# Weight blocks of the second expert layer fetched during attention, token rows issued ahead of them, and the gated outputs added by VectorE between tiles

## The edit

In the second expert layer the weight blocks of slot tiles 0 to 2 get buffers of their own, filled by SyncE at the end of its list for the attention; the ring of six then starts with tile 3. The slot rows that can be loaded at once are issued ahead of the ring's weights. Space comes from the attention's output, kept in a ring of six head pairs in place of eight. In both layers GpSimd's wide weighting of group 0 is gone: VectorE adds group 0 in two sets of four token tiles and three of the four sets of group 1 between slot tiles, each after the slot tile that `add_after` names; the rest is added after the last one. `LOW_BEFORE` moves the low halves of the last two chunks ahead of one more token tile's two scatters.

```diff
-    def __init__(self, sizes, sets):
+    def __init__(self, sizes, sets, add_after):
         self.NG = len(sizes)
         self.GROUPS = tuple((sum(sizes[:g]), n) for g, n in enumerate(sizes))
         self.GTILES = tuple(n + NE - 1 for n in sizes)
@@ -55,10 +55,11 @@
         self.MAXN = max(sizes)
         self.MAXJ = self.MAXN // 2
         self.SETS = sets
-
-
-PLAN1 = Plan((8, 16, 8), (1, 4, 4))
-PLAN2 = Plan((8, 16, 8), (1, 4, 4))
+        self.add_after = add_after
+
+
+PLAN1 = Plan((8, 16, 8), (2, 4, 4), {(0, 0): 22, (0, 1): 26, (1, 0): 44, (1, 1): 47, (1, 2): 50})
+PLAN2 = Plan((8, 16, 8), (2, 4, 4), {(0, 0): 36, (0, 1): 40, (1, 0): 45, (1, 1): 48, (1, 2): 51})
...
+        E0 = 0 if late is None else EARLY
+
+        def block_of(m):
+
+            return late.wearly[:, m] if m < E0 else wbuf[:, (m - E0) % WRING]
+
+        def part(m, i):
+
+            return block_of(m)[:, i * half:(i + 1) * half].bitcast(F16)
+
+        def bias_of(m, f):
+
+            return block_of(m)[:, 4 * half + f:4 * half + f + 1]
+
+        def krow_of(m):
+
+            return late.kearly[:, m] if m < E0 else kbuf[:, (m - E0) % WRING]
+
+        def weights_in(eng, m):
+
+            if m < E0:
+                eng.wait_ge(late.w_early[m], 32)
+            else:
+                eng.wait_ge(w_ready[(m - E0) % WRING], 32 * ((m - E0) // WRING + 1))
...
                 def weights(m):
-                    s = m % WRING
+                    s = (m - E0) % WRING
                     if late is not None and m in GBASE:
                         sp.wait_ge(late.placed, GBASE.index(m) + 1)
                     e = sp.value_load(owner[0:1, m:m + 1], min_val=0, max_val=NE - 1)
-                    if m >= WRING:
+                    if m - E0 >= WRING:
                         sp.wait_ge(down_done, m - WRING + 1)
                     sp.dma_start(wbuf[:, s], scr["wblk"][ds(e, 1)].rearrange("a p c -> p (a c)")).then_inc(w_ready[s], 16)
                     sp.dma_start(kbuf[0:2, s], scr["krow"][ds(e, 1)].rearrange("a p d -> p (a d)")).then_inc(w_ready[s], 16)
...
                     W.keep(sp, scr)
+                if late is not None:
+                    for i in loads_at(0):
+                        load(i)
                 sp.wait_ge(k_clear, 1)
-                for m in range(WRING):
+                for m in range(E0, E0 + WRING):
                     weights(m)
-                for i in loads_at(0):
-                    load(i)
+                if late is None:
+                    for i in loads_at(0):
+                        load(i)
                 for m in range(1, N):
-                    if m + WRING - 1 < N:
+                    if E0 + WRING <= m + WRING - 1 < N:
                         weights(m + WRING - 1)
                     for i in loads_at(m):
                         load(i)
...
-                            if g == 0:
-                                sp.wait_ge(weighed, 4)
-                            else:
-                                sp.wait_ge(added[g], 2 * len(tiles) * (i + 1))
+                            sp.wait_ge(added[g], 2 * len(tiles) * (i + 1))
...
-                def weigh_outputs():
-
-                    t0, n = GROUPS[0]
-                    tiles = slice(t0, t0 + n)
-                    pool.wait_ge(gathered[0][0], 2 * n * 16)
-                    if late is not None:
-                        pool.wait_ge(late.x_done, (t0 + n) // TPC)
-                    for k in range(2):
-                        nc.gpsimd.tensor_tensor(got[:, k, tiles, :], got[:, k, tiles, :],
-                                                gate[:, k, tiles, None].broadcast_to([P, n, D]), ALU.mult).then_inc(weighed, 1)
-                    for k in range(2):
-                        pool.wait_ge(weighed, 2 + k)
-                        nc.gpsimd.tensor_tensor(X[:, tiles, :], X[:, tiles, :], got[:, k, tiles, :], ALU.add).then_inc(weighed, 1)
...
-                    if g == 0:
-                        weigh_outputs()
...
+                def add_set(g, i):
+
+                    tiles = tiles_of_set(g, i)
+                    w = len(tiles)
+                    dve.wait_ge(gathered[g][i], 2 * w * 16)
+                    if late is not None:
+                        dve.wait_ge(late.x_done, tiles[-1] // TPC + 1)
+                    for k in range(2):
+                        for r, t in enumerate(tiles):
+                            if k == 1:
+                                dve.wait_ge(added[g], 2 * w * i + r + 1)
+                            V.scalar_tensor_tensor(X[:, t, :], got[:, k, t, :], gate[:, k, t:t + 1], X[:, t, :],
+                                                   ALU.mult, ALU.add).then_inc(added[g], 1)
+
                 if late is not None:
                     side(-1)
                 for m in range(N):
                     halves(m)
                     if late is not None:
                         side(m)
-                if late is not None:
-                    dve.wait_ge(late.x_done, NCH)
-                for g in range(1, NG):
+                    for g in range(NG):
+                        for i in range(SETS[g]):
+                            if plan.add_after.get((g, i)) == m:
+                                add_set(g, i)
+                for g in range(NG):
                     for i in range(SETS[g]):
-                        tiles = tiles_of_set(g, i)
-                        w = len(tiles)
-                        dve.wait_ge(gathered[g][i], 2 * w * 16)
-                        for k in range(2):
-                            for r, t in enumerate(tiles):
-                                if k == 1:
-                                    dve.wait_ge(added[g], 2 * w * i + r + 1)
-                                V.scalar_tensor_tensor(X[:, t, :], got[:, k, t, :], gate[:, k, t:t + 1], X[:, t, :],
-                                                       ALU.mult, ALU.add).then_inc(added[g], 1)
+                        if (g, i) not in plan.add_after:
+                            add_set(g, i)
...
+OTRING = 6
+EARLY = 3
...
-LOW_BEFORE = {NCH - 2: 17, NCH - 1: 21}
+LOW_BEFORE = {NCH - 2: 16, NCH - 1: 20}
...
-        self.OTh, self.OTl = sb("OTh", [P, 2, HB // 2, S], F16), sb("OTl", [P, 2, HB // 2, S], F16)
+        self.OTh, self.OTl = sb("OTh", [P, OTRING, S], F16), sb("OTl", [P, OTRING, S], F16)
...
+        self.wearly, self.kearly = sb("wearly", [P, EARLY, WBLK]), sb("kearly", [P, EARLY, D], F16)
+        self.k_clear, self.w_early = sem("k_clear"), [sem(f"w_early{m}") for m in range(EARLY)]
...
+    def early_weights(self, sp):
+
+        sp.wait_ge(self.k_clear, 1)
+        sp.wait_ge(self.placed, 1)
+        for m in range(EARLY):
+            e = sp.value_load(self.owner[0:1, m:m + 1], min_val=0, max_val=NE - 1)
+            sp.dma_start(self.wearly[:, m], self.scr["wblk"][ds(e, 1)].rearrange("a p c -> p (a c)")).then_inc(self.w_early[m], 16)
+            sp.dma_start(self.kearly[0:2, m], self.scr["krow"][ds(e, 1)].rearrange("a p d -> p (a d)")).then_inc(self.w_early[m], 16)
...
+                late.early_weights(sp)
...
                 def out_hi(u):
                     act.wait_ge(half_normed, 2 * u + 2)
-                    if head(u) == 0:
-                        wait(act, projected, CPB * (batch(u) - 1))
+                    wait(act, projected, CPB * ((u // 2 - OTRING) // (HB // 2) + 1))
                     r = slice(DB * (u % 2), DB * (u % 2 + 1))
-                    nc.scalar.activation(OTh[r, batch(u) % 2, head(u) // 2, :], O[r, :], ACT.Copy).then_inc(o_hi, 1)
+                    nc.scalar.activation(OTh[r, u // 2 % OTRING, :], O[r, :], ACT.Copy).then_inc(o_hi, 1)
...
+                G.memset(late.kearly[:], 0.0).then_inc(late.k_clear, 1)
```

More of the change, by code:

```diff
@@ L1158, in mixture @@
         half = FF // 2
-        w1h, w1l, w2h, w2l = (wbuf[:, :, i * half:(i + 1) * half].bitcast(F16) for i in range(4))
-        bias = wbuf[:, :, 4 * half:]
+        E0 = 0 if late is None else EARLY
[12 more added lines that the diff above has]
+                eng.wait_ge(w_ready[(m - E0) % WRING], 32 * ((m - E0) // WRING + 1))
         psK = psY[0][:].rearrange("p a d -> p (a d)")
@@ L1169, in mixture @@
             sem(n) for n in ("turned", "turned_out", "up_done", "relu_done", "h_hi", "h_lo", "down_done", "y_out"))
-        weighed, stored = sem("weighed"), sem("stored")
+        stored = sem("stored")
         added = [sem(f"added{g}") for g in range(NG)]
@@ L1298, in relu @@
                 def relu(m):
-                    h, s = m % 2, m % WRING
-                    act.wait_ge(w_ready[s], 32 * (m // WRING + 1))
+                    h = m % 2
+                    weights_in(act, m)
                     for a in range(2):
@@ L1306, in relu @@
                             f = 2 * a + i
-                            ins = A.activation(R[:, h, f, :], psZ[h][a][:, i, :], ACT.Relu, bias=bias[:, s, f:f + 1], scale=1.0 / WS)
```

(18 more changed lines are left out.)

## What the kernel has to compute

```python
x = x + banded_attention(layernorm(x))          # 16 heads, window 64
x = x + ffn(layernorm(x))                       # first expert layer
x = x + full_attention_block(layernorm(x))      # 4 x 1024 tokens, 8 heads of 64
x = x + ffn(layernorm(x))                       # second expert layer

def ffn(x):                                     # 4096 tokens of 128, E=8 experts, K=2
    xn = (x - mu) * rsqrt(var + LN_EPS) * gamma + beta
    probs = softmax(xn @ Wr + br)
    scores, idx = top_k(probs, K)
    full = stack([relu(xn @ W1[e] + b1[e]) @ W2[e] + b2[e] for e in range(8)], axis=2)   # 128 -> 512 -> 128
    sel_full = take_along_axis(full, idx[..., None], axis=2)
    c = einsum('ef,efh->eh', relu(b1), W2) + b2
    return x + sum(scores[..., None] * (sel_full - c[idx] + c.sum(0)), axis=2)
```

## Where the time went without the edit

| what | value |
|---|---|
| median of three runs | 1748.62 us (1747.48 to 1752.41) |
| profiled execution, its own time | 1743.56 us |
| its span | 1741.8 us |
| TensorE matmul busy | 1364.8 us (78%) |
| VectorE busy | 1316.2 us (76%) |
| ScalarE busy | 997.0 us (57%) |
| GpSimd busy | 1157.0 us (66%) |
| 1590 to 1640 us, second expert layer: TensorE, VectorE, ScalarE, GpSimd busy | 50.00, 39.69, 39.93, 27.78 us of 50.00 |
| 1492 to 1508 us, start of that layer: the same | 4.72, 2.17, 0.00, 9.46 us of 16.00 |
| start of TensorE's four turns of one slot tile, in 1565 to 1640 us | 3.06 us apart |

### Its profile

One profiled execution on the slowest core, in us unless ns is written; L12 is line 12 of the kernel. 1 busy time (PEld: TensorE's weight loads), 2 busy tenths in 40 slices (PEclk: granted clock), 3 DMA queues, 4 the chain that ended last, 5 costly groups with the idle time before them and its releaser, 6 DMA issues. The chain is left out here.

```text
span 1741.8 us, 35502 instructions
## 1 busy us (share of the span) xinstructions
PE 1364.8 (78%) x11891; PEld 757.4 (43%) x11891; DVE 1316.2 (76%) x2578; ACT 997.0 (57%) x2256; POOL 1157.0 (66%) x880
## 2 busy tenths in 40 slices
PE   4658888551898904799999999999999998469991
PEld 2347667451798902222223322222223222469881
DVE  6979999675677737578777888888787879458773
ACT  1369999550676703355556665556655664267760
POOL 5577777365772554477777887778887884371785
PEclk9889999855899966899999999999999999699996
DMA  5326000025897811101111100111011100458972
GB/s 149 88 62 200 0 0 0 11 91 171 263 301 221 260 44 38 25 21 25 24 25 24 25 18 20 28 28 28 16 37 25 25 13 13 153 165 262 297 231 80
DMA packets 102250, 152.83 MB, mean 88 GB/s; under 512 B 25064, under 2 KB 70632, under 8 KB 101608
## 3 DMA queue, kind: packets, MB, share of 16 engines
q1 hardware_dynamic: 77800, 117.92, 23.5%
q0 software_dynamic: 8192, 16.79, 3.0%
q10 hardware_dynamic: 16128, 16.46, 2.7%
HBM read 89.22 MB, written 35.55 MB: 72 GB/s over the span
## 5 line engine op out<-in xcount | busy, mean ns | idle before, releaser
L2100 POOL TENSOR_TENSOR bh_Es<-bh_Es,bh_E 128x1024 f32<-128x1024 f32 x186 | 461.6, 2481 | 37.7 <-ACT bh_E L2298 19.7
L2298 ACT ACTIVATE bh_E<-bh_psS 128x512 f32<-128x512 f32 x512 | 277.3, 594 | 214.0 <-PE bh_psS L2175 211.2
L2199 PE MATMUL bh_psO<-bh_E,bh_V 128*64 128x512 f32 x1024 | 275.4, 616 | 0.0
L2381 DVE TENSOR_REDUCE bh_Mx<-bh_psA 128x1 f32<-128x512 f32 x352 | 233.0, 686 | 24.9 <-PE bh_psA L2154 15.5
L2170 PE MATMUL bh_psS<-bh_QH,bh_KH 128*128 128x512 f16 x512 | 192.9, 387 | 7.1 <-ACT bh_E L2298 3.3
L2175 PE MATMUL bh_psS<-bh_QL,bh_K 128*128 128x512 f16 x512 | 190.5, 382 | 5.4 <-ACT bh_QL L2289 1.8
L460 POOL TENSOR_TENSOR a_Qx<-band_Q,band_headm 128x1024 f16<-128x1024 f16 x64 | 121.2, 1894 | 59.5 <-PE a_psS L621 59.5
L495 ACT ACTIVATE a_E<-a_psS,a_nb 128x128 f32<-128x128 f32 x512 | 149.0, 401 | 8.2 <-DVE a_nb L534 8.2
L2097 POOL TENSOR_TENSOR bh_Es<-bh_E 128x1024 f32<-128x1024 f32 x31 | 73.1, 2357 | 111.6 <-ACT bh_E L2298 109.0
L2375 DVE SCALAR_TENSOR_TENSOR bh_QL<-bh_psA,full_bkq,bh_KH 128x512 f16<-128x512 f32 x64 | 48.0, 750 | 101.3 <-ACT bh_KH L2282 96.1
L2381 DVE TENSOR_REDUCE bh_Mx<-bh_psO 128x1 f32<-128x512 f32 x160 | 109.7, 686 | 18.3 <-PE bh_psA L2154 17.9
(11 more groups left out here) (431 smaller groups left out, 4210.5 us busy)
## 6 DMA issues: line engine op xcount, KB each, us to landing
f1m_wbuf<-scratch_wblk SPq DMA_DIRECT2D x53, 514.0 KB
f2m_wbuf<-scratch_wblk SPq DMA_DIRECT2D x53, 514.0 KB
bh_QH<-bh_KH SPq DMA_DIRECT2D x64, 128.0 KB
f1m_xs<-scratch_xs SPq DMA_DIRECT2D x53, 128.0 KB
scratch_y<-f1m_ysb ACTq DMA_DIRECT2D x53, 128.0 KB
f2m_xs<-scratch_xs SPq DMA_DIRECT2D x53, 128.0 KB, 4.4
scratch_y<-f2m_ysb ACTq DMA_DIRECT2D x53, 128.0 KB
bh_K<-bh_KH SPq DMA_DIRECT2D x32, 128.0 KB
```

The lines of the kernel that those rows point to most:

```text
L2100: engine.tensor_tensor(Es[:], Es[:], E[:, t, :], ALU.add).then_inc(summed, 1)
L2199: ins = nc.tensor.matmul(psO[s][DB * a:DB * (a + 1), :], V[:, s, t, :], E[:, t, a * HALF:(a + 1) * HALF], start=(t == 0), stop=(t == KT - 1))
L2298: nc.scalar.activation(E[:, t, a * HALF:(a + 1) * HALF], score_bank(u, t, a)[:], ACT.Exp, scale=SCALE_B).then_inc(exp_done, 1)
L2381: V_.tensor_reduce(Mx[:, i // 2, i % 2:i % 2 + 1], row_bank(u % 2, i), AX_X, ALU.max).then_inc(max_done, 1)
```

## A guess before measuring

TensorE was taken to set the pace at 3.06 us a slot tile except where it starves, GpSimd's indirect DMAs the tail. Sum: 1748.6 - 13.5 - 13 - 3 + 5 = 1724 us, range 1714 to 1735.

## Measured

The edit saved 1.7% of the run time.

The changed kernel took 1718.92 us (median of four runs, 1718.13 to 1720.41) against 1748.05 us (1745.21 to 1752.41) for the one before: ratio 0.9832, 95% interval 0.981 to 0.9854. That is 29.1 us less; 24.6 us less was forecast.

A forecast was written before the change was run, and what follows sets the result against it.

The forecast's parts named there:

- the three places: Expert layers, where TensorE starves: second layer's start 13.5 us, GpSimd's weighting of group 0 13 us, last gathers 3 us.
- the tail: Last gathers: group 2's first gather, 5.83 us beside VectorE's adds, gives 3 us back in second layer, nothing in first.
- the start: Second layer's beginning: slot rows some 11.2 us earlier, last chunk's low half placed earlier for 2.5 us, together 13.5 us.
- The wide weighting on GpSimd: Group 0, both layers: it stops VectorE's halving and TensorE; missing matmuls worth about 6.5 us a layer, together 13 us.
- the cost of four sets at 0.7 us: Adds between slot tiles: each set delays TensorE about 0.7 us; five in second layer, two in first, about 5 us.
- The strongest way to slower: Ten sets hold TensorE or a gather 28 us, GpSimd's 15 us of scatters pin late chunks: about 1754 us; slower 0.03.

## Afterwards

### Why the prediction was right, and where it was too small

Forecast 1724 us (1714 to 1735), measured 1718.92: the way and the three places were right, the tail was undersized, and the start came out by two errors that cancel.

**Main cause.** Three waits were removed or shortened, and their gains add up. With the new start of the second layer alone, the kernel took 1731.77 us, 15.7 less than the 1747.42 of the kernel before. With group 0 also added by VectorE between slot tiles, group 1 still after the last one, it took 1722.68, another 9.1 less. With three sets of group 1 between slot tiles as well, which is the whole change, it took 1718.92, another 3.8 less.

**The second layer's start: 13.5 us forecast.** The new start alone gave 15.7 us by the medians and 14.9 in the traces, from the layer's start to its last output copy. The claim was that the rows would come 11.2 us earlier and the last chunk's low half with them, and 2.5 us more by its new place. Measured, the first turn moved from 16.4 to 5.0 us after the layer's start, 11.4 us, and the last low half from 64.1 to 51.1, 13.0 us. The sum is right, but its two terms are off in opposite directions, which is luck. The chain to the low half did not move along with the rows: GpSimd's first operation on a late chunk's scales came 22.86 us after the layer's start in place of 32.15, 9.3 us earlier and not 11.2, as GpSimd was still busy with its scatters (indirect DMAs of rows into slots), where before it had waited 10.85 us. From there to the last low half it took 28.2 us in place of 32.0, 3.8 less and not 2.5. It held 12 scatters in place of 14, and these took 12.3 us in place of 15.8.

TensorE's waits also moved. Before, it stood 5.05 and 3.33 us for the two low halves. In the changed kernel it waits 0.56 us for the first and not for the last, but stands 4.77 and 4.93 us, to 1521.04 and 1538.87 us, for ScalarE's copies of turned rows. These stood behind ScalarE's scaling of the late chunks, which had waited 2.98 and 3.45 us for GpSimd's scales. Timeline of ScalarE at the second:

```profile
1534.52 1.65 ACT L1729 ACTIVATE late_z<-X,late_zshift,late_zscale 128x128 f32<-128x128 f32 x4 [3.45 <-POOL late_zshift L1699]
...
1538.16 0.61 ACT L1304 ACTIVATE f2m_xT<-f2m_psX 128x512 f16<-128x512 f16 x1
```

Slot rows ahead of the weights, with nothing else changed, gained 7.3 us; the second weight block then landed only at 1508.6 us. The early blocks alone gained nothing (ratio 1.0005), as the rows stayed behind six weight issues. Of the 13.0 us by which the last low half moved in the changed kernel, the rows alone make 7.2. The rest is shared by the early blocks and the low halves' new place, which no run has apart. The traces put 1.9 us of it ahead of the first scales (24.8 to 22.86 us after the layer's start) and 3.8 behind them.

**The wide weighting on GpSimd: 13 us less the cost of four sets at 0.7 us, 10.2 us; measured 9.1.** A set is four token tiles, eight adds of VectorE. With the new start alone, where GpSimd ran its four operations of 2.1 to 2.7 us, four of VectorE's halving operations, which split the relu's output into two f16 halves, took 2.1 to 2.7 us in place of 0.43 and 0.69. Each ended 0.28 or 0.55 us after one of GpSimd's, and TensorE stood still for 4.6 us in each layer (4.9 and 4.2 in the kernel before). In the pair of kernels that differ in group 0 alone, the first layer fell from 203.2 to 198.8 us, and the second's stretch from the last low half to the last gather from 172.7 to 168.4. The forecast counted in a clock that fell at the stalls, 0.77 in the first layer. In the trace of the pair's slower kernel it stayed at 1.00 there, with 140 matmuls in place of 118, so the traces of this pair show the weighting at the lower of its two prices. With the weighting put back into the changed kernel, where the clock did fall to 0.77, the kernel took 10.9 us more, but part of that stands at a later wait.

The Trainium skill, "SBUF — State Buffer", section "Who interferes with whom", says that a VectorE instruction with two SBUF inputs contends with a GpSimd instruction that reads SBUF, and that whichever issues first has the shared ports for the whole instruction while the other "fully blocks". The two stretched subtractions, which have two inputs and end 0.55 us after GpSimd's operations, agree with it. The two casts between them have one input and were stretched to 2.12 and 2.57 us in the same way.

**The tail: the step that failed.** The forecast took 3 us back in the second layer and nothing in the first, "the sets between tiles meet GpSimd's gathers instead", and charged 0.7 us for each of three sets in the second. That is about 1 us net. Measured by the medians it was 3.8 us, and the pieces of the traces say 3.8 in the first layer and 3.5 in the second. Two things were mis-sized. First, a set between tiles does meet the gathers, but for 2.2 us only, and the longest gather then took 1.6 us in the first layer and 1.3 in the second; the single run of 24 or 32 adds after the last tile had stretched one gather to 5.2 and 5.8 us, on the way to the end in both layers. From the last output copy to the last set of adds, or to the last gather, it was 29.4 and 26.5 us with group 1 added after the last tile, and 24.9 and 21.6 in the changed kernel. Second, a set is cheaper: its eight adds take 2.18 us from first to last, not eight times 0.348 or 2.8, as they overlap. Three of them made the last output copy 0.8 us later in the first layer and 1.4 in the second. That is 0.3 to 0.5 us each on average, but they do not share it evenly: TensorE waited 1.19 and 0.27 us after the first of them in the first layer.

The Trainium skill, "SBUF — State Buffer", section "Who interferes with whom", reports that tensor_tensor did not stall a DMA where tensor_copy did, and infers as the reason that it takes only the read side of the shared ports while descriptor generation needs the write side. The adds here are another instruction, scalar_tensor_tensor with two SBUF inputs, and a long run of them did stretch one gather to 5.21 us; for this kernel the measurement decides. Which part of the gather was held, no run here shows.

**The strongest way to slower came in part.** It had all ten sets holding TensorE for their whole length and GpSimd's scatters pinning the late chunks. The scatters did take 2 of the 11.4 us, as told above, and TensorE's waits behind the scales are what is left of the start. The sets did not hold TensorE for their whole length: it was busy for 14.90 of 15 us where the second layer's first set of group 1 is added. The 1754 us named for this case does not follow from its terms either. Without the start's gain and with 28 us for the sets it is 1748.6 - 13 - 3 + 28 = 1760.6 us.

**Left over.** The attention, which the change barely touches, took 843.1 us in the profiled changed kernel and 839.3 before, and 838.7 to 842.4 in the six variants, with and without the early fetch and the ring of six. So no run ties the 3.8 us to the change.

### What to carry to other kernels

Look for stretches where several times the usual length stands beside an engine that is not the bottleneck: four wide GpSimd operations in each of two layers cost 9 us by stretching VectorE's short ones, although both engines had idle time on average. Where a long run of work was seen to hold up another engine, as 24 adds stretched a gather from 0.94 to 5.2 us here, put it in short sets beside the main loop and not in one run at the end. When a stage needs two inputs, ask what the second one does once the first is early: rows alone gave 7.3 us here and weights alone nothing, and both, with the low halves' new place, some 15. And ask which engine the earlier start runs into next: here GpSimd's scatters took 2 of 11.4 us.

### What the runs showed that was not expected

- One gather passed beside a run of 24 adds of 6.37 us in 1.08 us; the next took 5.21 us and ended 0.82 us after the run. The held gathers of the other kernels, of 4.2 to 5.9 us, ended 0.81 to 0.83 us after their runs of 24 or 32 adds. Beside sets of eight adds (2.18 us) the longest took 1.3 to 1.6 us.
- Eight scalar_tensor_tensor adds of 0.34 us each take 2.18 us in a row, 0.27 us apart.
- With group 0 weighted by GpSimd in the changed kernel, a wait of TensorE of 1.47 us for VectorE was followed by a granted clock of 0.63 on average over the next 4 us, a mean of stretches at 1.2 and at 2.4 GHz, and 31 matmuls in place of some 56. In the whole change, with the same three sets but no GpSimd weighting ahead of them, TensorE waited 1.19 us at the same set, and the clock stayed at 1.00 from 580 to 612 us. Why the same set cost more in the one than in the other stays open.
- The same weighting stopped TensorE for 4.9 us in the first layer of the kernel before (0.53 and 4.39 us, clock 0.77, 118 matmuls in 15 us) and for 4.6 us with the new start alone (1.86 and 2.75 us, clock 1.00, 140 matmuls). Each is one profiled execution.
